# Two accumulator banks for V and one for Q in the attention projections of a fused two-layer kernel

**Trace summary.** One profiled execution on the slowest core, in us unless ns is written; L12 is line 12 of the kernel. 1 busy time (PEld: TensorE's weight loads), 2 busy tenths in 40 slices (PEclk: granted clock), 3 DMA queues, 4 the chain that ended last, 5 costly groups with the idle time before them and its releaser, 6 DMA issues.

```text
span 7651.8 us, 65676 instructions; the slowest of 8 cores (7575.9 to 7651.8 us)
## 1 busy us (share of the span) xinstructions
PE 5413.5 (71%) x20280; PEld 2037.1 (27%) x20280; DVE 2223.5 (29%) x3840; ACT 2242.9 (29%) x3457; POOL 274.6 (4%) x482
## 2 busy tenths in 40 slices
PE   4676377878687686868683737777777777777776
PEld 0122133333233232323230312222222222222221
DVE  5434432323332232323137630202020202021201
ACT  2232200000000000000001026565656565656565
POOL 1000000000000000000200000000000000000000
PEclk9777678888888888878785758888888888888887
DMA  4000101010100101010101000000000000000101
GB/s 72 0 1 1 24 1 21 2 22 1 22 9 14 23 1 22 1 22 10 34 6 30 9 11 1 12 1 12 1 12 1 12 1 12 1 12 1 45 11 44
DMA packets 76490, 101.99 MB, mean 13 GB/s; under 512 B 13668, under 2 KB 50532, under 8 KB 74100
## 3 DMA queue, kind: packets, MB, share of 16 engines
q0 software_dynamic: 59824, 80.83, 6.7%
q1 hardware_dynamic: 12228, 16.80, 0.7%
q10 hardware_dynamic: 4096, 0.14, 0.0%
HBM read 144.86 MB, written 16.78 MB: 21 GB/s over the span
## 4 chain that ended last, share of the span: by engine, by line
PE 56%; ACT 14%; DVE 11%; DMA 8%; issue 6%; ACTq 3%; DVEq 2%; POOLq 0%; POOL 0%; SPq 0%
PE pbH L711 26%; ACT sexp L1022 6%; PE pbH L1012 6%; DMA wr_b<-WrT 5%; PE pbH L1029 4%; PE pbH L913 3%; PE pbH L992 3%; ACTq L144 2%; DVE su L699 2%; PE pbH L968 2%; PE pbH L794 2%; PE pbH L932 2%; PE pbH L523 2%; DVEq L144 1%; DVE xs L1050 1%
## 5 line engine op out<-in xcount | busy, mean ns | idle before, releaser
L711 PE MATMUL pbH<-su,wr_b 128*128 128x512 bf16 x8192 | 1967.0, 406 | 540.4 <-DVE su L699 274.0
L711 PEld LDWEIGHTS pbH<-su,wr_b 128*128 128x128 bf16 x8192 | 841.1, 103 | 1654.7 <-issue 812.0
L1022 ACT ACTIVATE sexp<-pbH 128x1024 bf16<-128x1024 f32 x1024 | 1010.3, 1023 | 275.4 <-PE pbH L1029 247.4
L426 ACT ACTIVATE lnsq<-xs 128x512 bf16<-128x512 bf16 x128 | 80.3, 627 | 3220.2 <-DVEq L111 2995.3
L1012 PE MATMUL pbH<-qaug,kaug 65*128 65x512 bf16 x2048 | 735.9, 453 | 234.7 <-ACT sexp L1022 233.8
L723 DVE TENSOR_TENSOR xs<-xs,pbH 128x512 bf16<-128x512 bf16 x512 | 352.3, 688 | 1660.5 <-PE pbH L711 1660.5
L1029 PE MATMUL pbH<-sexp,vaug 128*65 128x512 bf16 x2048 | 684.4, 418 | 43.9 <-ACT sexp L1022 43.9
L999 DVE TENSOR_TENSOR ohb<-pbH,rbs 64x512 bf16<-64x512 f32 x128 | 87.5, 684 | 1770.5 <-ACT rbs L996 1766.6
L699 DVE TENSOR_TENSOR su<-xn,gbs 128x512 bf16<-128x512 bf16 x1024 | 429.4, 425 | 70.0 <-issue 3.4
L1012 PEld LDWEIGHTS pbH<-qaug,kaug 65*128 65x128 bf16 x2048 | 164.5, 106 | 752.3 <-issue 750.8
L1029 PEld LDWEIGHTS pbH<-sexp,vaug 128*65 128x65 bf16 x2048 | 240.1, 122 | 361.6 <-issue 202.7
(11 more groups left out here) (167 smaller groups left out, 4330.5 us busy)
## 6 DMA issues: line engine op xcount, KB each, us to landing
wr_b<-WrT POOLq DMA_DIRECT2D x128, 256.0 KB, 4.0
out<-xs POOLq DMA_DIRECT2D x16, 1024.0 KB, 13.5
xs<-xT POOLq DMA_DIRECT2D x16, 512.0 KB, 18.4
stg<-WsT SPq DMA_DIRECT2D x64, 128.0 KB, 2.1
wfstg<-wfT SPq DMA_DIRECT2D x16, 512.0 KB, 3.9
wqk_b<-wqkv POOLq DMA_DIRECT2D x128, 64.0 KB, 2.4
wv_b<-wqkv POOLq DMA_DIRECT2D x64, 64.0 KB, 2.4
wo_b<-wout POOLq DMA_DIRECT2D x16, 256.0 KB, 4.0
```

The costliest lines, as they stand in the source:

```text
L711: e.matmul(out=self.pb[ob][:], lhsT=wr_b[:, i, kg, ob * 128:(ob + 1) * 128], rhs=rd(kg, cs), start=(first and kg == 0), stop=(last and kg ...
L1022: P.add("scalar", lambda e, s=s, bb=bb: e.activation(out=sexp[:, s, :], in_=self.pbH[bb // 2][:, 0:1024], func=AF.Exp), reads=(self.pb_r[b ...
```

**Timings so far.**

| | before |
|---|---|
| time, median of 2 runs | 7587.45 us (7579.5 to 7595.41) |
| profiled execution: time / span | 7653.34 us / 7651.8 us |
| TensorE matmuls busy | 5413.5 us (71%) |
| ScalarE busy | 2242.9 us (29%) |
| VectorE busy | 2223.5 us (29%) |
| spans of the 8 cores | 7575.9 to 7651.8 us |
| mean granted TensorE clock | 0.806 to 0.817 |

**Task.**

```python
xn = rms_norm(x, gamma)
qkv = (xn @ w_qkv).reshape(b, n, 3, HEADS, DIM_HEAD)      # 16 heads of 64, n = 2048
q, k, v = ...
sim = jnp.einsum('bhid,bhjd->bhij', q * scale, k)         # scale = 1/8
out = jnp.einsum('bhij,bhjd->bhid', softmax(sim), v)
return out.reshape(b, n, 1024) @ w_out
```

**Patch.** The value groups alternate between banks 0 and 1 in place of 3 and 4. All query groups use bank 5 in place of alternating between 3 and 4.

```diff
                     for tt2 in range(4):
                         jb = jc * 4 + tt2
                         tsl = slice(t0 + jb * 128, t0 + (jb + 1) * 128)
-                        bV = 3 if tt2 % 2 == 0 else 4
+                        bV = tt2 % 2
                         P.add("tensor", lambda e, tsl=tsl, bV=bV: [
                             e.matmul(out=self.pb[bV][0:128, 0:256], lhsT=self.xn[:, kg, tsl],
                                      rhs=wv_b[:, kg, :], start=(kg == 0), stop=(kg == G - 1))
...
                     for ic in range(4):
                         ics = slice(t0 + ic * TC, t0 + (ic + 1) * TC)
-                        bQ = 3 if ic % 2 == 0 else 4
+                        bQ = 5
                         xnr = tuple(self.xn_r[kg][4 * b + ic] for kg in range(G))
                         P.add("tensor", lambda e, h=h, ics=ics, bQ=bQ: [
                             e.matmul(out=self.pb[bQ][0:64, :], lhsT=wqk_b[:, kg, 64 * h:64 * h + 64],
```

**Effect.** New time over old: 1.0099, so slower.

| | before | after |
|---|---|---|
| time, median | 7582.91 us (10 runs) | 7661.7 us (11 runs) |
| shortest | 7579.5 us | 7643.09 us |
| ratio to before, 95% interval | | 1.0099, 1.0067 to 1.013 |
| profiled spans of the 8 cores | 7575.9 to 7651.8 us | 7623.0 to 7646.6 us |
| mean granted TensorE clock | 0.806 to 0.817 | 0.816 to 0.819 |

The kernel is slower by 1.0%, inside the two per cent that count as no change and clear of the measurement's uncertainty. Some executions of either kernel fall into a second, slower mode that inflates the medians, so the shortest executions and the rows of the profiles are compared beside the ratios. Shortest to shortest the change costs 63.6 us.

A forecast was written before the change was run, and what follows sets the result against it. The prediction took the exponentials' start to hang on ScalarE's chain, delayed by the second and fourth query groups: 1.6 us a head, 32 heads, 51 us over 7587, giving 7640 us, 8 times in 10 between 7600 and 7725.

The forecast's parts named there:

- one accumulator bank for all four query groups of a head: Last attention phase: each query group after a head's first waits for ScalarE's copy and square, about 1.2 us; 51 us in all.
- The value groups on the key banks cost nothing: Last attention phase: key banks are already squared before the value groups, and the next key group finds its bank read out.
- The second group pays about 1.3 us, of which the clock may give some back: Second query group waits for the first's square, some 1.3 us; part may return if the clock rises from 0.50.
- The third group waits for free: Third query group of a head: done by 5224.3, ahead of its own copy just before 5226.03, so no cost.
- The fourth group pays 0.3 us: Fourth query group of a head: ends at 5228.5, its copy began at 5228.39; 0.2 us, with the semaphore 0.3.
- The way to the other side: Query groups: gaps keep the clock at 0.50, 3.2 us a group for 1.9; about 7745 us; over 2% slower, chance 0.10.
- the rival: The case of clock 0.50 through the query groups: 4.2 us a head plus slower first score matmuls, about 7745 us; chance 0.10.

**Why the prediction was right, and where its terms were off.**

In what follows a query group is the 8 matmuls that project one chunk of 512 tokens. A head has four of them; ScalarE copies and squares each out of its bank, and a small norm matmul sums the squares. Heads come in fours; "first heads" are the first of each four, and so on. "The queries' part" is the time from a head's first query matmul to its first exponential, summed over the 32 heads of core 0.

**The main cause of the loss: one accumulator bank for all four query groups of a head.** A kernel that leaves the value groups where the change put them and has the query groups on two banks again, 5 and 3, took 7577.7 us in its shortest execution, against 7576.6 for the kernel before beside it and 7643.1 with the single bank. Its queries' part was 596.9 us, against 597.2 before and 652.3 changed. On one bank each group waits until ScalarE has copied and squared the one before (131.2 us of TensorE's waits, none before). The prediction said this and forecast 7640 us, from 7587 and 51 (which is 7638). Measured were 7661.7 us, 79 us above before between medians and 63.6 us between shortest executions, inside the forecast range of 7600 to 7725; the queries' part grew by 55.1 us.

**The value groups on the key banks cost nothing: right.** The kernel just told keeps this half of the change and runs as before.

**The second group pays about 1.3 us, of which the clock may give some back: right in kind.** It paid 36.2 us over 32 heads, 1.13 us each: 1.47 us in first and second heads, 1.18 in third, 0.40 in fourth. In the fourth heads this group had run partly at half clock before; delayed, it starts when the clock has already risen to 1.00. The prediction named this return and took nothing off for it, so its term of about 42 us was too high by 5.

**The third group waits for free: right.** In a kernel in which that group alone waits for the one right before it, TensorE sat idle 32.6 us ahead of it and the queries' part moved by 0.2 us. ScalarE was still busy with the chunk before, and the idle time only moved from the norm matmul behind it.

**The fourth group pays 0.3 us: the term that was mis-sized.** It paid 20.1 us, 0.63 a head, where about 10 us were forecast. The wait itself is 9.2 us, 0.29 a head, as forecast: two groups through one bank take 3.20 us from copy to copy (1.89 of matmuls, 1.08 of copy and square, 0.23 of two hand-overs), where ScalarE's chain took 2.85 to 3.10. The other 10.9 us are the clock, which the prediction did not look at here: it fell to 0.50 inside the fourth group behind a wait of 2.0 us, mostly in third and fourth heads, where the interval from copy to copy is 3.74 and 3.90 us and not 3.20. With scratch matmuls in that wait, whose output nobody reads, the interval was 3.20 us in every head.

**That the sum came out so near is partly luck.** Its terms err in opposite directions, 42 us for 36.2 and 10 for 20.1, and both were read from a single head, a fourth one. In that head, on the same core, the second group's delay cost 0.51 us from copy to copy (2.69 to 3.20) for 1.3, and the fourth's 1.16 us (2.85 to 4.01) for 0.3. Over all heads the second group cost more than in that one, since in first and second heads it had run at full clock before, and the fourth group cost less (0.10 us in first heads).

**The way to the other side, the clock at 0.50 through the query groups and 7745 us: a real mechanism, given too much reach.** In the changed kernel the gap of 1.31 us ahead of the second group did not keep the clock down: on core 0 all 32 second groups took 1.89 us, at 1.00. In other kernels it did happen. Where the second group alone waits, 4 of the 32 second groups ran at or near 0.50 throughout, 6.2 us in all. Where the fourth group alone waits, the queries' part grew by 43.9 us; 52.3 us of loss stand at the fourth group. There all 32 fourth groups were slowed, by 0.7 to 1.7 us each, and with scratch matmuls in the wait 43 of the 52.3 us came back. In the changed kernel 14 of the 32 kept the full clock and the other 18 lost 0.4 to 0.8 us each. What the change loses is thus not the sum of its three waits taken singly (42.6, 0.2 and 43.9 us). In first heads the reason is seen: the wait ahead of the fourth group is 1.01 us, and 2.01 us where that group alone waits. In the others the wait is 2.01 us in both kernels; that the earlier waits shift the groups against the rise and fall of the clock is argued, not shown.

**What the sum left out:** 6.7 us arise on core 0 outside the queries' part, mostly 0.9 us after first heads (54.36 to 55.27) and 0.55 after fourth, less 0.54 after second. The traces point to the second group's wait: where it alone waits, every core has 10 to 19 us more there, and where the third or the fourth group alone waits core 0 has no more than before. It is not shown, for two cores of the kernel in which the third group alone waits have 11 and 18 us more as well. What they consist of stays open. It is not the first score matmuls, which the rival had slower: the first four of a head on core 0 took 1.54 to 1.89 us before, in first and second heads, and 1.04 us at full clock after in 13 of these 16 heads; in third and fourth heads they took 1.77 to 1.89 us before and 1.89 after.

**What to carry to other kernels.**

Price a lost buffer by how far the loop through it exceeds the interval that was there before, not by the waits that appear. Here the loop of matmuls and evacuation on one bank is 3.20 us. The intervals before were 1.73 to 2.8 us ahead of the second group's copy, where TensorE set the pace, and then 3.16 to 4.3 and 2.85 to 3.10 us, the evacuating engine's own chain. The difference is 36.2 us, next to nothing and 9.2 us over 32 heads, which is what the waits cost at full clock; 32.6 us of new wait ahead of the third group cost 0.2 us. Do it for heads of every position in a four, since one is not like the next. Then look at the granted clock behind each new gap on TensorE: where the fourth group alone waited, a wait worth 9.2 us cost 52.3 at that place, through the matmuls that followed. The Trainium skill, page "Perfetto Trace Analysis", section "Matmuls", advises to let independent matmul groups rotate through different banks; here two banks sufficed: TensorE never waited ahead of a query group, and the queries' part took 596.9 us against 652.3 with one.

**What the hardware showed that was not expected.**

- With the fourth group alone waiting, an idle stretch of 2.01 us behind work at full clock was followed by half clock from about 0.7 us into the next group, which then took 2.99 us for 1.91. The length of the gap does not decide it alone. In the changed kernel, 6 of the 8 second heads of a four have the same gap of 2.0 us ahead of the fourth group and keep the full clock through it, as this one on core 0:

```profile
4606.97 1.89 PE L968 MATMUL pbH<-xn,wqk_b 128*64 128x512 bf16 x8 [2.01 <-ACT sqst L976]
...
4606.97:4608.86 1.89, 1.89 (x9) 0.84 (x9) 0.47 (x1) 0.94 (x2) 0.00 (x0) 1.00 0.00 0
```

- 224 scratch matmuls, 54.3 us of TensorE's busy time, shortened the queries' part of the kernel in which the fourth group alone waits from 641.1 to 596.7 us on core 0; the stretches behind gave 11.9 us back (2341.4 to 2353.3). The clock stayed at 1.00 through every fourth group there. Shortest executions, from two sets of runs, are 24.8 us apart (7618.8 and 7594.0); the intervals of the two ratios overlap.
- The clock can rise from half to full while TensorE does nothing. In the changed kernel, in a second head (windows of core 0: stretch, length, PE, PEld, DVE, ACT, POOL busy, clock, DMA) it was 0.50 through 3.41 us of back-to-back matmuls, rose within the wait of 1.31 us behind them, and was 1.00 for the whole next group of 1.89 us:

```profile
4594.56:4597.97 3.41, 3.41 (x9) 1.24 (x8) 0.68 (x1) 0.58 (x1) 0.00 (x0) 0.50 0.00 0
4597.97:4599.20 1.23, 0.21 (x1) 0.00 (x0) 0.00 (x0) 0.93 (x2) 0.00 (x0) 0.76 0.00 0
4599.20:4601.20 2.00, 1.71 (x8) 0.80 (x8) 0.00 (x0) 0.15 (x1) 0.00 (x0) 1.00 0.00 0
```
